# The third normalisation in natural pixel order, with the patch order written by its product and by GpSimd's sum

## The diff under test

`preload` and `scatter` take their operands in natural pixel order, in two pieces of 288 columns for each t. ScalarE's squares and copies follow them: the copies become one instruction of 576 elements for each t. The uncentred copy goes to `h`, a buffer that is free at that time. VectorE's product, two instructions of 128x576 before, becomes six of 128x192, one for each band of three patches and each t; it reads natural order and writes the patch order, the innermost three elements of its output 64 elements apart. `pixels_out(i)` waits only for the bands that it reads. GpSimd's sum reads both operands in patch order.

```diff
         def piece(i, t, g):
-            if i != 2:
-                return PS[:, XB[i][t] + g, 0:HS], slice(g * HS, (g + 1) * HS)
-            return PS[:, XB[i][t] + g, 0:(2 - g) * BAND], slice(2 * g * BAND, (2 + g) * BAND)
+            return PS[:, XB[i][t] + g, 0:HS], slice(g * HS, (g + 1) * HS)
+
+        def rows_of(a, i):
+            return a.rearrange("p q (r i c j) -> p i q r c j", r=2, i=NP, c=RV)[:, i, :, :, :, :]
...
-                        last = nc.gpsimd.tensor_tensor(px, px, patches(xs[1][:, t, :], i), ALU.add)
+                        last = nc.gpsimd.tensor_tensor(px, patches(h[:, t, :], i), patches(xs[1][:, t, :], i), ALU.add)
...
             def preload(t):
-                for i in range(NP):
-                    nc.tensor.matmul(band(XB[2][t], i), idn, patches(xc[:, t, :], i), start=(i % 2 == 0), stop=False,
+                for g in range(2):
+                    nc.tensor.matmul(PS[:, XB[2][t] + g, 0:HS], idn, cut(xc, t)[:, g, :], start=True, stop=False,
                                      skip_group_check=True)
...
             def scatter(t, kind):
-                for i in range(NP):
-                    last = nc.tensor.matmul(band(XB[2][t], i), eout_bd[:, kind, TB * t:TB * (t + 1), :].rearrange("p b c -> p (b c)"),
-                                            patches(pick, i), start=(kind == 0), stop=True, skip_group_check=True)
-                    if kind == 1 and i > 0:
+                for g in range(2):
+                    last = nc.tensor.matmul(PS[:, XB[2][t] + g, 0:HS], eout_bd[:, kind, TB * t:TB * (t + 1), :].rearrange("p b c -> p (b c)"),
+                                            pick[:, g * HS:(g + 1) * HS], start=(kind == 0), stop=True, skip_group_check=True)
+                    if kind == 1:
                         last.then_inc(xc_rdy, 1)
...
+                pe.wait_ge(y_rdy, 2 * T + T * ((2 * i + pair(i) - 1) // NP + 1))
                 for t in range(T):
-                    pe.wait_ge(y_rdy, 2 * T + t + 1)
                     for p in range(2 * i, min(2 * i + 2, NPT)):
...
                 def keep(t):
-                    if i != 2:
-                        last = nc.scalar.copy(cut(xc, t), half(0, XB[i][t]))
-                    else:
-                        for g in range(2):
-                            src, px = piece(i, t, g)
-                            last = nc.scalar.copy(xc[:, t, px], src)
-                    last.then_inc(xc_copied, 1)
+                    nc.scalar.copy(cut(xc, t), half(0, XB[i][t])).then_inc(xc_copied, 1)
...
                 act.wait_ge(scat_done, t + 1)
-                for g in range(2):
-                    src, px = piece(2, t, g)
-                    last = nc.scalar.copy(xs[2][:, t, px], src)
-                last.then_inc(scat_copied, 1)
+                nc.scalar.copy(cut(h, t), half(0, XB[2][t])).then_inc(scat_copied, 1)
...
                 dve.wait_ge(rwide_rdy, i + 1)
+                if i == 2:
+                    dve.wait_ge(xc_copied, T * i + T)
+                    for b in range(NP):
+                        for t in range(T):
+                            nc.vector.tensor_tensor(y[:, t, b * BAND:(b + 1) * BAND].rearrange("p (j q r c) -> p q r c j", j=NP, q=4, c=RV),
+                                                    rows_of(wide(i, t), b), rows_of(quarters(xc, t), b), ALU.mult).then_inc(y_rdy, 1)
+                    return
```

## What the kernel has to compute

```python
x = x + _L0_conv_ref(_ln_c(x), L0_conv_W_trans)
t = _to_tokens(x)
t = t + _L0_ffn_ref(_ln_t(t), ...)      # ends in outputs.at[b, flat_idx].add(weighted)
x = _from_tokens(t, x)
x = x + _L1_conv_ref(_ln_c(x), ...)     # the third normalisation is this _ln_c
t = _to_tokens(x)
t = t + _L1_ffn_ref(_ln_t(t), ...)
x = _from_tokens(t, x)

def _ln_c(v, eps=1e-06):
    m = jnp.mean(v, axis=1, keepdims=True)
    s = jnp.var(v, axis=1, keepdims=True)
    return (v - m) / jnp.sqrt(s + eps)

# in _L1_conv_ref: patches as rows; x is 24x24, padded to 27x27 with R = 9
x = jnp.einsum('bchw,oc->bohw', x, Wconv) + bconv[None, :, None, None]
x = x.reshape(B, C, r, h, r, w).transpose(0, 1, 3, 5, 2, 4).reshape(B, C, h * w, r * r)
a = x @ Wa.T + ba
b = x @ Wb.T + bb
c = x @ Wc.T + bc
y = a @ (jnp.swapaxes(b, -1, -2) @ c) / r
```

## Baseline

| | before |
|---|---|
| time, median of 3 runs | 125.85 us (125.71 to 126.03) |
| profiled execution | 125.97 us, span 124.0 us |
| granted TensorE clock, mean | 0.972 |
| PE busy | 109.7 us (88%) |
| DVE busy | 69.0 us (56%) |
| ACT busy | 47.8 us (39%) |
| POOL busy | 64.6 us (52%) |
| chain that ended last | PE 54%, DVE 28%, issue 7%, DMA 2% |

### Its profile

The page is one execution under the profiler, slowest core; times in us unless marked ns, Lnnn a source line. Parts: engine busy times, 40 slices in busy tenths (PEclk is TensorE's granted clock), DMA queues, the critical chain, the costliest instruction groups (busy, mean ns, idle before and its releaser), DMA issues.

```text
span 124.0 us, 2295 instructions
## 1 busy us (share of the span) xinstructions
PE 109.7 (88%) x845; PEld 74.3 (60%) x845; DVE 69.0 (56%) x144; ACT 47.8 (39%) x106; POOL 64.6 (52%) x66
## 2 busy tenths in 40 slices
PE   6988979868899999999999999999999989848940
PEld 4656638564343576668776766775998865524420
DVE  0077599745998960438692206523073257824982
ACT  4472712082000032725953473232302417604653
POOL 8990499004578989999999994800000000091000
PEclk9999999999999999999999999999999999975699
DMA  3930071000000000000000000000000000010005
GB/s 98 283 22 9 8 150 33 5 0 0 0 0 3 0 0 5 0 0 0 3 0 0 5 0 3 0 5 0 0 0 0 0 0 5 5 24 0 5 0 190
DMA packets 7532, 2.67 MB, mean 22 GB/s; under 512 B 5838, under 2 KB 7008, under 8 KB 7521
## 3 DMA queue, kind: packets, MB, share of 16 engines
q1 hardware_dynamic: 7233, 2.10, 7.4%
q10 hardware_dynamic: 288, 0.43, 1.0%
HBM read 1.93 MB, written 0.59 MB: 20 GB/s over the span
## 4 chain that ended last, share of the span: by engine, by line
PE 54%; DVE 28%; issue 7%; DMA 2%; ACT 2%; POOL 2%; SPq 1%; DVEq 1%; ACTq 0%; POOLq 0%
DVE prods L1253 7%; PE PS L900 6%; PE PS L829 5%; PE PS L617 5%; PE PS L746 5%; PE PS L731 5%; PE PS L884 4%; DVE prods L1284 4%; PE PS L911 4%; PE PS L875 3%; DMA fw<-in_L_ffn_ffn_w 2%; PE PS L966 2%; PE PS L724 2%; PE PS L687 2%; PE PS L795 2%
## 5 line engine op out<-in xcount | busy, mean ns | idle before, releaser
L419 POOL TENSOR_TENSOR y<-x,h 128x192 f32<-128x192 f32 x6 | 3.3, 596 | 28.2 <-DVE h L1243 28.2
L1059 ACT ACTIVATE sq<-PS 128x288 f32<-128x288 f32 (+2 forms) x16 | 6.4, 416 | 25.1 <-PE PS L731 18.4
L617 PE MATMUL PS<-sq 128*128 128x288 f32 (+1 forms) x44 | 14.6, 452 | 1.1 <-POOL sq L500 1.1
L1284 DVE TENSOR_TENSOR prods<-PS,vpad 128x432 f32<-128x432 f32 x24 | 12.8, 599 | 1.9 <-PE PS L746 1.9
L540 POOL TENSOR_TENSOR prods<-prods 128x576 f32<-128x576 f32 x8 | 11.7, 1480 | 3.0 <-DVE prods L1284 2.8
L731 PE MATMUL PS<-prods,cst 128*128 128x288 f32 x44 | 12.4, 420 | 0.2 <-POOL prods L540 0.2
L731 PEld LDWEIGHTS PS<-prods,cst 128*128 128x128 f32 x44 | 7.8, 189 | 5.5 <-POOL prods L540 1.9
L617 PEld LDWEIGHTS PS<-sq 128*128 128x128 f32 x44 | 8.2, 208 | 4.2 <-POOL sq L500 1.1
L526 POOL TENSOR_TENSOR prods<-q_sb,kpad 128x576 f32<-128x576 f32 x6 | 7.7, 1331 | 4.6 <-ACT kpad L1093 4.6
L568 POOL TENSOR_TENSOR x<-x,prods 128x576 f32<-128x576 f32 x7 | 9.8, 1405 | 0.6
L1079 ACT ACT_TABLE_LOAD x7 | 9.0, 1283 | 2.2 <-PEq L1499 1.7
(11 more groups left out here) (169 smaller groups left out, 212.5 us busy)
## 6 DMA issues: line engine op xcount, KB each, us to landing
result<-y SPq DMA_DIRECT2D x2, 288.0 KB, 2.1
prods<-in_x SPq DMA_DIRECT2D x2, 144.0 KB, 3.1
prods<-in_x ACTq DMA_DIRECT2D x1, 288.0 KB, 3.7
cst<-consts SPq DMA_DIRECT2D x1, 271.0 KB, 3.0
ew<-in_L_ffn_weight SPq DMA_DIRECT2D x4, 64.0 KB, 7.8
ew<-in_L_ffn_weight SPq DMA_DIRECT2D x1, 256.0 KB, 7.9
cst<-consts SPq DMA_DIRECT2D x1, 160.0 KB, 2.8
cst<-consts ACTq DMA_DIRECT2D x1, 128.0 KB, 3.0
```

The lines of the kernel that those rows point to most:

```text
L617: nc.tensor.matmul(PS[:, bank, 0:width], sq[:, 0, 0:P], sq[:, 0, 0:width], start=True, stop=True)
L1284: nc.vector.tensor_tensor(prods[:, t, m * TRI:(m + 1) * TRI, q * QS:(q + 1) * QS].rearrange("p n (r c) -> p n r c", c=WW), PS[:, ring(2 * ...
```

## Forecast, written ahead of the run

It took one chain through the engines as the bound, ScalarE setting the pace up to the product (75.5 us); with earlier transposes the first bias addition came at about 77.6 against 78.98, 1.35 us in all: 124.5 us, range 123.9 to 125.3.

## On the chip

Change in run time: -1.9%.

| | before | after |
|---|---|---|
| time, median of 10 runs each | 126.07 us | 123.90 us |
| ratio, 95% interval | | 0.9812 (0.9775 to 0.9849) |
| profiled execution | 125.97 us, span 124.0 us | 125.93 us, span 123.9 us |
| granted TensorE clock, mean | 0.972 | 0.969 |
| PE / DVE busy | 109.7 / 69.0 us | 108.1 / 70.0 us |

The change made the kernel faster, by 1.9%: 0.9812 of 125.85 us is 123.5 us, 2.4 us less. A second series of runs of the changed kernel gave 0.9826 (0.9803 to 0.9849), 2.2 us less. The prediction was 124.5 us with a range down to 123.9, so the direction was right and the gain was bigger than the range allowed.

A forecast was written before the change was run, and what follows sets the result against it.

The forecast's parts named there:

- The read costs, not the pieces: TensorE's scatter: 1152 columns in natural order cost what the gate's product costs, 2.18 us, against 3.37 in patch order.
- Scatter to product: Scatter to VectorE's product: squares about 0.57 us earlier, single copy 0.1 us shorter; some 0.7 us reach the product, at 75.5.
- Product to bias addition: Transposes start at 76.4 instead of 77.8, six products end at 77.6 to 77.8, first bias addition about 77.6 against 78.98.
- the 0.75 us a piece that would have made the kernel slower: VectorE's product: writes jumping 64 elements cost twice, 0.75 us each; bias addition slips 1.0 us, time 126.9; slower 0.06.
- GpSimd and the preloads bring nothing: GpSimd's sum keeps its size and slack; the two preloads lie before other waits and bring next to nothing.
- Everything behind follows from that: After VectorE's first bias addition of the patches: all later work follows from its start, forecast 1.35 us earlier.

## Review

### Why the kernel got faster, and why by more than was forecast

The main cause of the measured gain (2.2 to 2.4 us, 0.9812 of the time before) is that the path from the start of the experts' scatter to the first bias addition of the patches went from 9.57 to 7.98 us, 1.59 us. What brings the time is above all that TensorE now reads the scatter's operand in neighbouring columns: 576 columns take 1.24 instead of 1.82 us. With ScalarE's copy in one instruction instead of two (0.3 us) that brings the normalisation's product forward to 5.73 us after the scatter's start, from 6.75; and it ends the last scatter, which runs beside the product, early enough for the transposes to start 1.03 us after the product's start instead of 1.60. The six bands of the product keep the gain. They write the patch order now, which makes the product 2.2 us long instead of 1.42; with the short scatters but every transpose waiting for the whole product, the path took 9.26 us and the kernel 0.9978 of the time before. The bands bring nothing of their own: with the product in halves but the long scatter nothing was gained, and with one short last scatter and the old contiguous product the way from product to bias addition was 2.27 us, against 2.25 with the bands.

The rest of the gain was made in the last stage, in which the change edits nothing, by a fall of the granted clock that came later.

Point by point:

- **The read costs, not the pieces: right.** The prediction took 2.18 us for 1152 columns in natural order against 3.37; it was 2.21. With half of the images read in neighbouring columns (their reordering left out) and the same pieces, three pieces of 192 took 1.24 us where the patch-ordered ones took 1.82. The Trainium skill, SBUF — State Buffer, in its note on "cachelines" (section on the DMA port swizzle), says that each access which crosses to a new 16-byte line pays; a read with steps of 12 bytes does that at most of its steps, and with that the trace agrees. The same note says that a step of up to 4 float32 elements is free; the step here is 3 and cost 0.58 us for 576 columns, so there the trace differs, and the measurement decides.
- **Scatter to product, 0.7 us forecast, 1.02 measured: a term that was sized too small.** The start of the squares came 0.54 us earlier (0.57 forecast). But from there to the root it went from 2.94 to 2.58 us (0.36, where 0.1 was counted for the copy): the copy holds ScalarE 0.52 us instead of 0.82, from its start to that of the next square. And 0.12 us came between root and product: before, the widening started 0.16 us after the reciprocal's end, behind a scatter that ran beside it to the same moment; now TensorE is idle 0.40 us when the reciprocal is ready.
- **Product to bias addition, 0.7 us forecast, 0.57 measured: nearly right.** Six products took 2.21 us in a row, 0.37 each (0.39 forecast, from a row whose mean is 398 ns), and the first bias addition follows the sixth directly. The reordering isn't free on VectorE, though. Contiguous products took 449 ns for 288 elements and 752 for 576, from which 0.35 us can be estimated for 192; the reordering ones took 500 ns. That is 0.15 us each, far from the 0.75 us a piece that would have made the kernel slower, and it hardly shows, since the transposes of the first two patches (1.03 us after the product's start, 1.09 us long) end at nearly the same time as the sixth product.
- **GpSimd and the preloads bring nothing: right for the time.** GpSimd's sum took 776 ns a piece instead of 639, but its slack held. The preload ahead of the expert stage gave 0.17 us (7.63 to 7.46 us from the second normalisation's product to the copy of the transposed picks), which is lost again before the expert multiplications (6.08 to 6.27 us).
- **"Everything behind follows from that": the step that failed.** The prediction carried the gain at the first bias addition unchanged to the end, with nothing for the last stage. Up to the weight load of the last stage that holds: 27.70 us from the first bias addition, before and after. Behind it, the changed kernel took 11.60 and 11.80 us to the first result sum in two traces, the kernel before 12.40. TensorE waits there for the weights, and around the end of that wait the granted clock falls to 0.50: in the kernel before at 110.15 us, just ahead of the stage's first multiplication at 110.20; in the changed kernel 1.7 us behind the first in one trace (112.7 against 110.99) and 0.4 us behind it in the other. With four idle multiplications in that wait the clock stayed full, the stage took 11.02 us in the kernel before, and that kernel went to 0.9925 of its time. So the low clock costs the kernel before some 0.9 us, and the changed kernel less of it: from the first multiplication to the first result sum 0.87 us less in one trace and 0.35 in the other, whose remaining 0.25 us came from a shorter transfer of the weights.

The two parts are 1.59 and 0.35 to 0.87 us, 1.9 to 2.5 us together, and 2.2 to 2.4 were measured; the forecast was 1.35 us. The direction rests on a mechanism that held, but 0.24 us of the missing gain come from terms of the changed stage and the larger part from a stage that the forecast put at nothing.

What stays open is the size of the second part. It is read from single traces, both of executions in which the clock fell near 68 us as well. The mean granted clocks of the executions behind the ratios support that less time is spent at the low clock: 0.962 to 0.973 in all 23 of the kernel before whose clock is on record, 0.983 to 0.986 in six of the ten of the changed one and 0.966 to 0.967 in the other four. These four took the same time as the six (123.57 to 124.08 and 123.55 to 123.99 us), so how long the low clock lasts doesn't by itself set the time. By times, the changed kernel with four idle multiplications in the wait was 1.3 us (ratios) or 2.0 us (its two executions at full clock) faster than the kernel before with the same, where 1.6 was expected; that neither bears the share out nor refutes it. The four multiplications alone made the changed kernel some 0.5 us faster and the kernel before 0.9, by which the share would be about 0.4 us. The start of the kernel also varies by itself: the second normalisation's product began between 52.38 and 53.52 us in eight traces in which nothing ahead of it was changed. And why the fall of the clock comes later in the changed kernel wasn't tried.

### What to carry to other kernels

When two engines both hold up the same start, look at which one ends last before cutting the other's work: here a finer product brought nothing beside the long scatter, and beside the short one its cut kept 1.28 us that the longer, reordering product would have taken. Put the reordering where it can be hidden: the patch-ordered reads cost TensorE about half as much again, on the path; the reordering product cost VectorE 0.15 us a piece beside transposes that ran anyway. And where TensorE waits long for a DMA, look at the granted clock behind the wait before adding up a gain: work moved in time can meet another clock. A few idle multiplications in the wait kept it full in both traces that had them (11.02 and 11.11 us).

### What the hardware showed that was not expected

A last stage in which the multiplications, their shapes and their number were the same took between 11.0 and 12.5 us, by where the granted clock fell. Counted from the stage's first multiplication, which leaves the transfer of the weights out, the eight traces stand in one order: the later the fall, the shorter the rest (a minus sign: the clock fell ahead of it).

| trace | fall of the clock after the first multiplication | weight load to first multiplication | first multiplication to first result sum |
|---|---|---|---|
| before, half of the images not reordered | -0.2 us | 3.60 us | 8.89 us |
| before | -0.05 us | 3.52 us | 8.88 us |
| before, product in halves | 0.3 us | 3.58 us | 8.61 us |
| changed, second trace | 0.4 us | 3.27 us | 8.53 us |
| changed, transposes waiting for all products | 0.6 us | 3.55 us | 8.34 us |
| changed, first trace | 1.7 us | 3.59 us | 8.01 us |
| before, wait filled | no fall | 3.56 us | 7.46 us |
| changed, wait filled | no fall | 3.67 us | 7.44 us |

The low clock lasted 3.4 us in the first trace of the changed kernel and 6.8 us in the second.

Reordering costs each of the three engines that do it here: TensorE's read 1.82 instead of 1.24 us for 576 columns, VectorE's product of 192 elements 500 ns instead of an estimated 350, and GpSimd's sum with both read operands in patch order 776 ns, where it took 639 with one; GpSimd had the slack for it. The profile shows VectorE's cost as follows, in the view of one line (minimum, median and maximum ns), for the reordering product:

```profile
L1238 DVE TENSOR_TENSOR y<-PS,xc x6: 492/500/506, 75.5 to 77.2; 128x192 f32<-128x192 f32 x6
```

and for the contiguous one in halves, in the kernel before:

```profile
L1245 DVE TENSOR_TENSOR y<-PS,xc x4: 448/449/458, 78.7 to 79.8; 128x288 f32<-128x288 f32 x4
```

The first has a third fewer elements and takes longer. The two also differ in the number of elements that lie next to each other in the reads, so which of the accesses costs was not tried.
